# Projections in fp32 against three products of rounded parts, with GpSimd making the parts

### What does this kernel compute?

```python
# layer 0
h = ln(x) * (1 + scale) + shift
q = h @ Wq.T; c_kv = h @ Wkd.T; k = c_kv @ Wku.T; v = c_kv @ Wvu.T   # 4 key heads, rope on q and k
x = x + softmax(mask(q @ k.T / 4)) @ v @ Wo.T
# layer 1
qkv = (ln(x) * (scale1 + 1) + shift1) @ Wqkv.T + qkv_bias
qn, kn = q / norm(q) * sm, k / norm(k)
x = x + (softmax(qn @ kn.T + attn_bias) @ v @ Wproj.T + bproj) * gamma1
h = gelu((ln(x) * (scale2 + 1) + shift2) @ Wfc1.T + bfc1)
x = x + (h @ Wfc2.T + bfc2) * gamma2
```

### What does the change do?

Layer 1's qkv projection and the output projections of both layers become three products each: hi x lo, hi x hi and lo x hi. GpSimd splits Wo, Wqkv and Wproj early, and splits layer 1's h for all eight norms (VectorE did so for the MLP's four). It also adds layer 1's residual, but for the last one. For the outputs ScalarE makes `o_hi` in a copy more; `o_lo` is made by VectorE in layer 0 and GpSimd in layer 1. The MLP's weights are split in units 2 and 3, before at setup and in unit 2. Wqkv and Wproj are staged in `bg`; `g_hi` and `g_lo` lie in buffers that are free by then.

```diff
 @@ gpsimd
+            def add_residual(p):
+                pool.wait_ge(pair_taken, 2 * (DI["projected", p] + 1))
+                pool.wait_ge(bias_added, p % B + 1)
+                pool.tensor_tensor(xs[:, p % B], xs[:, p % B], scaled, ALU.add).then_inc(x_ready, 1)
+            def split_weights(w, hi, lo, parts, ready):
...
+                for part in range(parts):
...
+                    pool.tensor_copy(hi[:, cols], w[:, cols]).then_inc(w_parts_hi, 1)
+                    pool.wait_ge(w_parts_hi, weights_split[0])
+                    pool.tensor_tensor(lo[:, cols], w[:, cols], hi[:, cols].bitcast(f32), ALU.subtract).then_inc(ready, 1)
+            def split_h(m):
+                pool.wait_ge(xb_taken, XI["norm", m] + 1)
+                if m >= UNITS + 2:
+                    pool.wait_ge(fc1_done, NF * (m - UNITS - 1))
+                pool.tensor_copy(h_hi[:, m % 2], hT[:]).then_inc(h_hi_ready, 1)
+                pool.wait_ge(h_hi_ready, m - B + 1)
+                pool.tensor_tensor(h_lo[:, m % 2], hT[:], h_hi[:, m % 2].bitcast(f32), ALU.subtract).then_inc(h_parts, 1)
+            def split_outputs(p):
+                pool.wait_ge(xb_taken, XI["gathered", p] + 1)
+                pool.tensor_tensor(o_lo[:], oT, o_hi[:].bitcast(f32), ALU.subtract).then_inc(o_parts, 1)
...
+            pool.wait_ge(wo_in, 16)
+            split_weights(wo_sb[:], wo_hi[:], wo_lo[:], 2, wo_parts)
             make_rstd(3)
...
             make_v(2)
-            split_w(0)
+            pool.wait_ge(wqkv_in, 32)
+            split_weights(wqkv_sb, wqkv_hi[:], wqkv_lo[:], 6, wqkv_parts)
             make_rstd(4)
             clear_maxima(3)
+            pool.wait_ge(wproj_in, 16)
+            split_weights(wproj_sb, wproj_hi[:], wproj_lo[:], 2, wproj_parts)
...
             for k in range(2, UNITS):
...
                     make_v(n)
+                if layer(k - 1) == 1:
+                    split_outputs(k - 1)
                 add_bias(nn)
-                if k == 2:
-                    split_w(1)
+                if k < 4:
+                    split_w(k - 2)
+                if layer(k - 1) == 1:
+                    add_residual(k - 1)
+                split_h(nn)
                 make_rstd(k + 3)
...
             add_bias(NORMS - 2)
+            split_outputs(UNITS - 1)
             make_rstd(NORMS - 1)
+            split_h(NORMS - 2)
             add_bias(NORMS - 1)
+            split_h(NORMS - 1)
 @@ scalar, take_gathered
+                if p > 0:
+                    act.wait_ge(o_parts, p)
+                nc.scalar.activation(o_hi[:].rearrange("p c t -> p (c t)"), ps[:, XB, :], ACT.Copy)
                 nc.scalar.activation(oT.rearrange("p c t -> p (c t)"), ps[:, XB, :], ACT.Copy).then_inc(xb_taken, 1)
 @@ vector, residual (layer 1) and unit
-                    dve.wait_ge(pair_taken, 2 * (DI[use] + 1))
-                    dve.wait_ge(bias_added, b + 1)
-                    nc.vector.tensor_tensor(xs[:, b], xs[:, b], scaled, ALU.add).then_inc(x_ready, 1)
+                    if p == UNITS - 1:
...
+                        nc.vector.tensor_tensor(xs[:, b], xs[:, b], scaled, ALU.add).then_inc(x_ready, 1)
...
                 maxima(k, 2, 1)
+                if p >= 0 and layer(p) == 0:
+                    split_outputs(p)
...
-                if k >= UNITS - 2:
-                    split_h(k - (UNITS - 2))
                 norm_stats(k + 3)
 @@ tensor, project_qkv (layer 1)
+                    for h, w in ((h_hi, wqkv_lo), (h_hi, wqkv_hi), (h_lo, wqkv_hi)):
+                        if h is h_lo:
+                            pe.wait_ge(h_parts, n - B + 1)
+                        for c in range(NC):
+                            last = mm(ps[:, XB, col:col + n1 - n0], h[:, n % 2, c, t * P:(t + 1) * P], w[:, c, n0:n1],
+                                      start=c == 0 and w is wqkv_lo, stop=c == NC - 1 and h is h_lo)
 @@ tensor, project_outputs
-                    for c in range(NC):
-                        last = mm(ps[:, bank, t * C:(t + 1) * C], oT[:, c, t * P:(t + 1) * P], w[:, c, :],
-                                  start=c == 0, stop=c == NC - 1)
+                    for parts, w in ((o_hi, lo), (o_hi, hi), (o_lo, hi)):
+                        if parts is o_lo:
+                            pe.wait_ge(o_parts, p + 1)
+                        for c in range(NC):
+                            last = mm(ps[:, bank, t * C:(t + 1) * C], parts[:, c, t * P:(t + 1) * P], w[:, c, :],
+                                      start=c == 0 and w is lo, stop=c == NC - 1 and parts is o_lo)
```

More of the change, by code:

```diff
@@ L149, in build @@
         wo_sb = sb("wo_sb", [P, NC, C])
-        wqkv_sb = sb("wqkv_sb", [P, NC, 3 * C])
-        wproj_sb = sb("wproj_sb", [P, NC, C])
+        wo_hi, wo_lo = sb("wo_hi", [P, NC, C], f32r), sb("wo_lo", [P, NC, C], f32r)
+        wqkv_hi, wqkv_lo = sb("wqkv_hi", [P, NC, 3 * C], f32r), sb("wqkv_lo", [P, NC, 3 * C], f32r)
+        wproj_hi, wproj_lo = sb("wproj_hi", [P, NC, C], f32r), sb("wproj_lo", [P, NC, C], f32r)
+        o_hi, o_lo = sb("o_hi", [P, NC, T], f32r), sb("o_lo", [P, NC, T], f32r)
         wfc1_sb = w_ada1_sb[:].rearrange("p k n -> p (k n)")[:, 0:NC * HID].rearrange("p (k n) -> p k n", k=NC)
@@ L163, in build @@
         bias_f = sb("bias_f", [P, 2, NT, T])
-        bias_hi = sb("bias_hi", [P, 2, NT, T], f32r)
-        bias_lo = sb("bias_lo", [P, 2, NT, T], f32r)
+        bias_parts = sb("bias_parts", [P, 2, 2, NT, T], f32r)
+        bias_hi, bias_lo = bias_parts[:, 0], bias_parts[:, 1]
         biased_f = w_ada_sb[:].rearrange("p k n -> p (k n)")[:, NC * T:NC * T + NT * T]
@@ L183, in build @@
         bg = sb("bg", [P, B, 2, C])
+        stage = bg[:].rearrange("p b a c -> p (b a c)")
+        wqkv_sb = stage[:, 0:NC * 3 * C].rearrange("p (k n) -> p k n", k=NC)
+        wproj_sb = stage[:, NC * 3 * C:NC * 4 * C].rearrange("p (k n) -> p k n", k=NC)
         stats = sb("stats", [P, NT, 6])
@@ L222, in build @@
         h_hi, h_lo = sb("h_hi", [P, 2, NC, T], f32r), sb("h_lo", [P, 2, NC, T], f32r)
-        g_hi, g_lo = sb("g_hi", [P, NF, T], f32r), sb("g_lo", [P, NF, T], f32r)
+        g_hi, g_lo = qr, bias_parts[:].rearrange("p a b t k -> p (a b t) k")
         early = vaug[1][:].rearrange("p a t h s -> p (a t h s)")
@@ L261, in build @@
         dve_step, still_set = sem("dve_step"), sem("still_set")
+        w_parts_hi, wo_parts, wqkv_parts, wproj_parts, o_parts = (sem("w_parts_hi"), sem("wo_parts"), sem("wqkv_parts"),
+                                                                  sem("wproj_parts"), sem("o_parts"))
         h_hi_ready, h_parts, g_hi_ready, g_parts = sem("h_hi_ready"), sem("h_parts"), sem("g_hi_ready"), sem("g_parts")
@@ L302, in _ @@
             sp.dma_start(out_bias_sb[:, 1], rows(bfc2)).then_inc(bias_in, 16)
-            sp.dma_start(wproj_sb[:], wide(wprojT)).then_inc(wproj_in, 16)
+            sp.dma_start(wproj_sb, wide(wprojT)).then_inc(wproj_in, 16)
             sp.dma_start(bfc1_sb[:], bfc1T).then_inc(bfc1_in, 16)
@@ L358, in add_bias @@
                                    ALU.add).then_inc(bias_added, 1)
+            def add_residual(p):
+                pool.wait_ge(pair_taken, 2 * (DI["projected", p] + 1))
+                pool.wait_ge(bias_added, p % B + 1)
+                pool.tensor_tensor(xs[:, p % B], xs[:, p % B], scaled, ALU.add).then_inc(x_ready, 1)
+            weights_split = [0]
+            def split_weights(w, hi, lo, parts, ready):
+                w, hi, lo = (a.rearrange("p k n -> p (k n)") for a in (w, hi, lo))
+                width = w.shape[1] // parts
+                for part in range(parts):
+                    cols = slice(part * width, (part + 1) * width)
+                    weights_split[0] += 1
+                    pool.tensor_copy(hi[:, cols], w[:, cols]).then_inc(w_parts_hi, 1)
[11 more added lines that the diff above has]
+                pool.tensor_tensor(o_lo[:], oT, o_hi[:].bitcast(f32), ALU.subtract).then_inc(o_parts, 1)
             def split_w(n):
@@ L405, in _ @@
             make_v(2)
-            split_w(0)
+            pool.wait_ge(wqkv_in, 32)
+            split_weights(wqkv_sb, wqkv_hi[:], wqkv_lo[:], 6, wqkv_parts)
             make_rstd(4)
             clear_maxima(3)
+            pool.wait_ge(wproj_in, 16)
+            split_weights(wproj_sb, wproj_hi[:], wproj_lo[:], 2, wproj_parts)
+            pool.wait_ge(wqkv_parts, 6)
+            pool.wait_ge(wproj_parts, 2)
             pool.wait_ge(bias_in, 64)
@@ L448, in take_norm @@
                     act.wait_ge(ada1_ready, 2)
-                if m > UNITS:
-                    act.wait_ge(h_parts, m - UNITS)
+                if m > B:
+                    act.wait_ge(h_parts, m - B)
                 ada, at_scale, at_shift = ((adaT0, 0, 2), (adaT1, 4, 8), (adaT1, 6, 10))[L]
@@ L731, in residual, with split_outputs @@
                                             ALU.mult).then_inc(pair_taken, 2)
-                    dve.wait_ge(pair_taken, 2 * (DI[use] + 1))
```

(43 more changed lines are left out.)

### Where does the old version spend its time?

The page is one execution under the profiler, slowest core; times in us unless marked ns, Lnnn a source line. Parts: engine busy times, 40 slices in busy tenths (PEclk is TensorE's granted clock), DMA queues, the critical chain, the costliest instruction groups (busy, mean ns, idle before and its releaser), DMA issues.

```text
span 274.3 us, 6205 instructions
## 1 busy us (share of the span) xinstructions
PE 256.0 (93%) x2472; PEld 177.5 (65%) x2472; DVE 185.5 (68%) x511; ACT 142.7 (52%) x260; POOL 80.0 (29%) x130
## 2 busy tenths in 40 slices
PE   8888799989998999999999999999789989999992
PEld 3545466657656656765665565567456779999991
DVE  2356835768695554766887888899875657968561
ACT  2132455454554554556777777777766672325230
POOL 3321741192879222312424231440300302100000
PEclk9999999999999999999999999999999999999998
DMA  7992016005000000000000000000000000101101
GB/s 187 372 338 60 1 34 278 1 2 153 4 0 2 4 0 2 0 2 0 2 2 0 4 0 4 0 2 0 2 0 4 2 0 2 38 0 41 38 2 43
DMA packets 8189, 11.16 MB, mean 41 GB/s; under 512 B 1496, under 2 KB 7008, under 8 KB 8032
## 3 DMA queue, kind: packets, MB, share of 16 engines
q1 hardware_dynamic: 7456, 10.67, 11.8%
q10 hardware_dynamic: 704, 0.08, 0.2%
HBM read 9.69 MB, written 1.06 MB: 39 GB/s over the span
## 4 chain that ended last, share of the span: by engine, by line
PE 84%; DVE 8%; ACT 3%; issue 2%; DVEq 0%; ACTq 0%
PE ps L969 12%; PE ps L1044 10%; PE ps L1062 9%; PE ps L1182 8%; PE ps L1168 7%; PE ps L1012 6%; PE ps L975 5%; PE ps L1092 5%; PE ps L1034 4%; PE ps L1069 4%; PE ps L918 3%; PE ps L1001 3%; PE ps L1023 3%; DVE stack L707 3%; PE ps L951 2%
## 5 line engine op out<-in xcount | busy, mean ns | idle before, releaser
L707 DVE TENSOR_REDUCE stack<-ps 128x2 f32<-128x324 f32 (+1 forms) x128 | 67.5, 586 | 33.0 <-PE ps L1012 32.8
L490 ACT ACTIVATE prob<-ps 128x768 f32<-128x768 f32 (+1 forms) x64 | 55.2, 915 | 29.2 <-PE ps L1044 29.2
L1044 PE MATMUL ps<-q,qk 32*128 32x256 f32 (+1 forms) x512 | 33.3, 374 | 0.1
L1062 PE MATMUL ps<-prob,vaug 128*32 128x256 f32 (+1 forms) x512 | 30.9, 358 | 1.5 <-issue 0.5
L1044 PEld LDWEIGHTS ps<-q,qk 32*128 32x128 f32 x512 | 23.2, 184 | 10.3 <-issue 9.5
L329 POOL TENSOR_SCALAR var_eps<-mv 128x2 f32<-128x2 f32 x12 | 2.7, 223 | 90.0 <-DVE mv L643 90.0
L547 ACT ACTIVATE prob<-ps,bfc_sb 128x256 f32<-128x256 f32 x32 | 14.6, 478 | 23.9 <-PE ps L1168 23.6
L969 PE MATMUL ps<-wqkv_sb,hT 128*128 128x512 f32 (+1 forms) x64 | 23.0, 492 | 0.0
L1062 PEld LDWEIGHTS ps<-prob,vaug 128*32 128x32 f32 x512 | 13.8, 109 | 12.5 <-issue 5.4
L484 ACT ACTIVATE q<-ps 128x256 f32<-128x256 f32 x32 | 12.2, 382 | 15.1 <-PE ps L1023 14.9
L495 ACT ACTIVATE oT_raw<-ps 128x256 f32<-128x256 f32 x32 | 12.3, 384 | 12.6 <-PE ps L1062 12.6
(11 more groups left out here) (123 smaller groups left out, 516.2 us busy)
## 6 DMA issues: line engine op xcount, KB each, us to landing
w_ada_sb<-in_w_ada1T SPq DMA_DIRECT2D x1, 1536.0 KB, 8.7
w_ada_sb<-in_wfc1T SPq DMA_DIRECT2D x1, 1024.0 KB, 5.2
gamma<-gamma_dram SPq DMA_DIRECT2D x1, 1024.0 KB, 6.8
w_ada_sb<-in_wfc2T SPq DMA_DIRECT2D x1, 1024.0 KB, 5.4
out<-xs SPq DMA_DIRECT2D x4, 256.0 KB, 2.9
wqkv_sb<-in_wqkvT SPq DMA_DIRECT2D x2, 384.0 KB, 9.0
xs<-in_x SPq DMA_DIRECT2D x2, 256.0 KB, 3.6
w_ada_sb<-in_w_adaT SPq DMA_DIRECT2D x1, 512.0 KB, 4.1
```

Source lines behind the costliest of these rows:

```text
L490: nc.scalar.activation(prob[:, g % 2, 2 * a:2 * a + 2, 0:cols], ps[:, bank:bank + 2, 0:cols], ACT.Exp, scale=scale).then_inc(exp_done, 1)
L707: nc.vector.tensor_reduce(stack[:, k % 2, :, GROUP * g + 2 * a + j, D], ps[:, bank_of(*use) + j, 0:cols].rearrange("p (t k) -> p t k", t=N ...
L1044: last = mm(ps[:, bank, col:col + T - q0], qk[slot(j), key_at(k, g), kt * P:(kt + 1) * P], q2[slot(j), g % 2, q0:T], start=not opened, sto ...
L1062: last = mm(ps[slot(j), OB, q0:T], vaug[L][:, k % 2, kt, j if L == 0 else GROUP * g + j, :], prob[:, g % 2, j, kt * T:kt * T + T - q0], st ...
```

### How long did it take before?

| engine | busy us | share of the span |
|---|---|---|
| TensorE products | 256.0 | 93% |
| TensorE weight loads | 177.5 | 65% |
| VectorE | 185.5 | 68% |
| ScalarE | 142.7 | 52% |
| GpSimd | 80.0 | 29% |

### What was expected?

TensorE was taken to bound the kernel nearly everywhere (93% busy, 84% of the chain). Sum: 277.05 - 6.5 (TensorE) + 4.7 (given back) - 1.5 (VectorE) = 273.7 us, range 270 to 277.5 us.

### What happened to the run time?

About level: a run takes 0.48% more time than it did.

The changed kernel takes 277.81 us (median of 20 runs, 276.64 to 279.32) against 276.82 us for the kernel before in 20 runs: ratio 1.0048, 95% interval 1.0029 to 1.0067. That is a loss of 0.5%, small but clear of the noise. The profiled execution took 276.64 us, its span is 274.4 us.

A forecast was written before the change was run, and what follows sets the result against it.

The forecast's parts named there:

- 4.7 us given back: Waits the change adds: about 3 us in unit 3, about 0.7 us in unit 5, about 1 us at the end.
- TensorE saves 6 to 7 us.: Three-part products: eight output projections save 0.3 us each (2.3 us), four qkv 0.9 to 1.2 us each (3.6 to 4.8 us).
- wide products would be cheaper by the column: Layer 1's qkv: 512-column products hide weight loads better, so a unit saves perhaps 1.2 us instead of 0.9 us.
- About 3 us once in unit 3, because GpSimd's weights stand ahead of the parts of h.: Unit 3: GpSimd's second set of MLP weights (9.7 us) makes qkv and rstd wait, about 3 us once.
- The 0.7 us forecast for unit 5: Unit 5: the residual's addition stands ahead of the parts of h on GpSimd, costing about 0.7 us.
- VectorE gains about 1.5 us, since it loses an addition and the parts of h.: Unit 6, where VectorE leads the chain: without a 0.69 us addition and the parts of h, about 1.5 us gained.
- The strongest way to the other side: Units 2 to 6: GpSimd's order holds VectorE, then TensorE, 2 us each; ends at 280 us; slower by over 1%: 0.12.
- The end gives back about 1 us.: Last output projection: it waits for an added copy and a 1.3 us subtraction, about 1 us.

### Why was the prediction wrong?

The forecast was 273.7 us, 3.3 us faster: 6.5 us saved by TensorE's shorter products, 4.7 us given back, 1.5 us gained on VectorE. Measured were 277.81 us against 276.82 us, 1.0 us slower. Times of one part of the kernel below are stretches, from the first product of the output projection in one unit to that in the next.

The main cause: the shorter products were paid for on GpSimd, twice. With the second set of MLP weights split later, nothing else changed, the kernel took 274.97 us, so the order in GpSimd's queue cost 2.8 us (2.5 us by the stretches). With, besides, the value bias and the output bias left out, so that GpSimd filled where it had read and added, it took 271.81 us, another 3.2 us (2.7 us by the stretches). The same fills in the kernel before brought only 0.7 us (276.62 to 275.96 us) and nothing from unit 2 on, so about 2 us or somewhat more of it came with the change. GpSimd's shorter queue hardly explains that: its own work had 0% of the chain with the weights split later, without and with the fills, while VectorE's share fell from 11% to 4%.

The first of these had been forecast, at 3 us. The miss of 4.3 us is the second, about 2 us, where the forecast had put a gain on VectorE, and a saving of TensorE that came through only in part.

- "TensorE saves 6 to 7 us." The size was right: a unit's qkv went from 1.91 + 1.72 + 1.73 = 5.36 us to 1.59 + 1.39 + 1.37 = 4.35 us (with the weights split later), a projection from 1.73 to 1.43 us, together 4 x 1.0 + 8 x 0.3 = 6.4 us. (That wide products would be cheaper by the column did not show: f32r products of 512 columns took (1.59 + 1.39) / 12 = 0.25 us, those of 256 columns 0.12 us.) That all of it would shorten the run was wrong, and this step failed. From unit 2 to 3 most came through (27.36 to 26.26 us), but from unit 4 to 5, where TensorE saves 1.3 us, the kernel went from 23.33 to 23.21 us only. With GpSimd's fills in both kernels it went from 23.32 to 22.64 us: about half of what was missing there had been lost on VectorE (below), the other half, by the chain, beside ScalarE. With two thirds of the qkv products left out as well, 12 us of TensorE's time, that stretch took 23.21 us still and the kernel 274.58 us, against 274.97 us with those products (the weights split later in both). ScalarE's two exponentials, with the copy behind them and the products that wait for it, make a loop of 5.3 us beside which qkv lies; TensorE had filled 5.33 us. A busy share of 93% and a chain of 84% told what ended last, not how close the next engine was.
- "About 3 us once in unit 3, because GpSimd's weights stand ahead of the parts of h." Right: the stretch from unit 3 to 4 fell from 26.92 to 23.98 us when they were split later. The 0.7 us forecast for unit 5, where the residual's addition stands ahead of the parts, did not come: TensorE's qkv products had no idle time before them there.
- "VectorE gains about 1.5 us, since it loses an addition and the parts of h." This step failed with the wrong sign. VectorE's busy time rose from 185.5 to 192.8 us with fewer instructions. The sum had put at nothing the four subtractions that make layer 0's `o_lo`, 3.6 us of VectorE's time; with the parts of h (5.4 us) and three additions (2.1 us) gone, VectorE would still have had about 3.9 us less to do, so its other instructions took about 11 us longer. GpSimd's additions now fell on its short steps: the last step of the head norms, 225 ns before, took 558 ns in the mean and 1.23 us where a 1.28 us addition had begun 0.13 us ahead of it. The shorter products changed the order in time: before, the addition began 0.15 us after that step, and with fp32 products over the same parts the step took 272 ns in the mean, though steps beside it were longer. The Trainium skill, SBUF — State Buffer, section "SBUF: two separate sides", says that a VectorE instruction with two SBUF inputs and a GpSimd instruction that reads SBUF exclude each other for a whole instruction; the traces agree, since the step was 0.23 us again beside a fill, which reads nothing. What lengthened the normalization (494 to 578 ns, and 584 ns with the fills) stays open.
- "The strongest way to the other side: GpSimd's order holds VectorE and then TensorE 2 us in each of units 2 to 6." The engine was right and the mechanism was not: the order held one unit, and the reads cost 0.2 to 0.6 us in each stretch from unit 2 on (the weights split later, without and with GpSimd's fills).
- "The end gives back about 1 us." About half of that: the stretch from unit 7's projection to the last one grew from 18.61 to 18.88 us (TensorE waited 0.92 us instead of 0.43 us for ScalarE, which has one copy more there), and inside the last projection TensorE waited another 0.2 us for the subtraction. No run isolated it. The added copy had been counted only here; in unit 4 the changed kernel's chain passes it too (0.60 us).

Open stays why the stretch from unit 1 to 2 grew from 26.47 to 27.13 us, though TensorE's projection is 0.3 us shorter there. VectorE's added subtraction (0.89 us in the mean) and GpSimd's gate products, which begin 1.8 us later (72.34 against 70.55 us), both fall in it; neither was taken away. The chain there is VectorE's for ten microseconds (74.06 to 84.22 us), and for six before (77.89 to 83.94 us).

### What carries over to other kernels?

Where one engine is nearly full, look for the second longest loop through the same stretch before counting a saving in full; a run that leaves out still more of the work shows that floor, with whatever else is held in it. Work that is moved to an idle engine is priced by its place in that engine's queue, and, between GpSimd and VectorE, by what it reads while the other works.

### What did the runs show of the hardware that was not expected?

A VectorE step of 64 columns with two SBUF operands took 1.23 us beside a GpSimd addition and 0.23 us beside a GpSimd fill; maxima that read PSUM took 2.49 us for four beside the addition or alone. In the run with fp32 products over the parts, TensorE, after two idle microseconds out of 3.2, was granted 0.50 of its clock (1.2 GHz) for the next 2.8 us.
